# A first Mamba block whose bf16 parts are split by TensorE in PSUM, with the GpSimd groups moved

**Trace summary.** The page is one execution under the profiler, slowest core; times in us unless marked ns, Lnnn a source line. Parts: engine busy times, 40 slices in busy tenths (PEclk is TensorE's granted clock), DMA queues, the critical chain, the costliest instruction groups (busy, mean ns, idle before and its releaser), DMA issues.

```text
span 160.7 us, 1616 instructions; the slowest of 8 cores (156.7 to 160.7 us)
## 1 busy us (share of the span) xinstructions
PE 116.2 (72%) x455; PEld 66.9 (42%) x455; DVE 107.9 (67%) x292; ACT 76.1 (47%) x174; POOL 45.2 (28%) x66
## 2 busy tenths in 40 slices
PE   6519995259666987975999598949989751785820
PEld 1207564048442346841323196325553440564410
DVE  1412069999964724899966999769614398999451
ACT  3015475960007812899999941323330599800000
POOL 1130405999999640000028000000001025400010
PEclk9955559957999699999555555699999999598796
DMA  3997000000000000000000000000000000000000
GB/s 88 238 299 161 7 0 0 0 4 0 4 0 0 0 2 0 0 0 0 4 0 0 0 2 0 0 2 0 6 0 0 0 0 0 0 0 0 0 0 16
DMA packets 761, 3.35 MB, mean 21 GB/s; under 512 B 112, under 2 KB 176, under 8 KB 624
## 3 DMA queue, kind: packets, MB, share of 16 engines
q1 hardware_dynamic: 752, 3.25, 8.0%
HBM read 3.19 MB, written 0.07 MB: 20 GB/s over the span
## 4 chain that ended last, share of the span: by engine, by line
PE 36%; DVE 25%; issue 17%; ACT 10%; DMA 5%; POOL 2%; DVEq 1%; SPq 1%; POOLq 0%; ACTq 0%
DVE state_all L921 7%; DMA table_mid<-in_mid 5%; PE psum L584 5%; PE psum L529 4%; PE psum L539 3%; ACT decay L712 3%; DVE read_all L1000 3%; DVE top L965 3%; PE psum L520 3%; PE psum L575 3%; PE psum L515 2%; PE psum L405 2%; POOL state_all L291 2%; ACT above L755 2%; PE psum L436 1%
## 5 line engine op out<-in xcount | busy, mean ns | idle before, releaser
L436 PE MATMUL psum<-read_all,table_mid 128*128 128x256 f32 x64 | 19.9, 458 | 12.9 <-DVE read_all L928 12.8
L921 DVE TENSOR_TENSOR_SCAN state_all<-decay,state_all 128x1024 f32<-128x1024 f32 x8 | 21.2, 2655 | 0.6 <-ACT decay L712 0.4
L436 PEld LDWEIGHTS psum<-read_all,table_mid 128*128 128x128 f32 x64 | 13.7, 229 | 17.3 <-DVE read_all L928 15.4
L269 POOL TENSOR_TENSOR gn_rs<-gn_var,neg_half 64x1 f32<-64x1 f32 x4 | 2.2, 552 | 60.2 <-DVE gn_var L861 60.2
L755 ACT ACTIVATE above<-attn,neg_top 128x256 bf16<-128x256 f32 x42 | 18.4, 501 | 0.0
L965 DVE MAX8 top<-psum 128x8 f32<-128x256 f32 x42 | 15.2, 418 | 3.0 <-PE psum L539 3.0
L539 PE MATMUL psum<-above,push 128*128 128x256 bf16 x42 | 13.1, 359 | 4.9 <-ACT above L755 4.0
L388 PE MATMUL psum<-zeros 128*128 128x512 bf16 x49 | 15.2, 457 | 1.2 <-DVE zeros L1094 1.2
L291 POOL TENSOR_TENSOR state_all<-dtu,b_copy 128x1024 f32<-128x1024 f32 x4 | 11.5, 2874 | 10.1 <-DVE dtu L904 7.4
L712 ACT ACTIVATE decay<-dt,negA 128x255 f32<-128x255 f32 x32 | 13.2, 494 | 1.7 <-DVE dt L902 1.7
L708 ACT ACTIVATE negA<-negA 128x16 f32<-128x16 f32 x2 | 0.4, 216 | 22.4 <-DVE negA L884 22.4
(11 more groups left out here) (232 smaller groups left out, 229.8 us busy)
## 6 DMA issues: line engine op xcount, KB each, us to landing
table_late<-in_late SPq DMA_DIRECT2D x1, 1216.0 KB, 13.6
table_mid<-in_mid SPq DMA_DIRECT2D x1, 749.5 KB, 8.8
table_early<-in_early SPq DMA_DIRECT2D x1, 457.0 KB, 5.6
rows<-in_rows SPq DMA_DIRECT2D x1, 352.0 KB, 14.2
rows<-in_rows SPq DMA_DIRECT2D x1, 208.0 KB, 13.9
table_first<-in_first SPq DMA_DIRECT2D x1, 128.5 KB, 2.7
out<-out_sb SPq DMA_DIRECT2D x1, 64.0 KB, 2.0
```

The source lines that it names most:

```text
L436: ins = pe.matmul(bank(MAMBA_BANK["y"]), W["ident"], read[g][:, j, :], start=False, stop=(g == NCH - 1 and j == PER - 1))
L921: dve.tensor_tensor_scan(flat, decay[g][:].rearrange("p j t -> p (j t)"), flat, 0.0, ALU.mult, ALU.add).then_inc(m["scanned"], 1)
```

**Timings so far.**

- time, 3 runs: 160.6 us median (160.36 to 161.14)
- profiled execution, its own time: 162.44 us
- its span, slowest core (all 8: 156.7 to 160.7): 160.7 us
- busy: PE, DVE, ACT, POOL: 116.2, 107.9, 76.1, 45.2 us
- granted clock of TensorE, 8 to 24 us / 24 to 32 us: 0.50 / 0.92 to 0.93
- table mid: the transfer in the chain of waits ends at: 10.77 us
- first block: first of two GpSimd drives (L291): 2.35 us
- first block: last scan (L921), no GpSimd drive beside it: 42.33 us, 2.28 us long
- combining the weights (L484 to L489 on PE): 12.64 to 15.83 us
- GpSimd busy in 44 to 48, 48 to 52, 52 to 56 us: 3.92, 3.80, 2.54 us

**Reference program.**

```python
def mamba(x, ...):                       # L0: 4 chunks of DM=16 channels, DI=32; L2: DI=128
    xc, z = split(x @ W_in.T)
    xc = silu(causal_conv4(xc) + b_conv)
    x_dbl = xc @ W_xproj.T
    dt = softplus(x_dbl[..., :RK] @ W_dt.T + b_dt)
    Bm, Cm = x_dbl[..., RK:RK+NS], x_dbl[..., RK+NS:]      # NS = 16 states
    a = exp(dt[..., None] * -exp(A_log))
    bx = dt[..., None] * Bm[:, :, None, :] * xc[..., None]
    h_t = a_t * h_(t-1) + bx_t ;  y_t = sum_n h_t[n] * C_t[n]
    return ((y + xc * D_par) * silu(z)) @ W_outp.T
x = x + L0(_gn(x));  x = x + L1(_gn(x));  x = x + L2(_gn(x));  return x + L3(_gn(x))
```

**Change tried.** The rates exp(A_log) are no longer negated; the time step is kept as minus dt instead, and the ScalarE exponential of the rates moves from ahead of the normalisation to behind the logarithm. In the first block the remainders of B and C are formed by TensorE, which adds minus the rounded part into the PSUM bank; VectorE (B) and ScalarE (C) then only round out of PSUM. GpSimd has no part in splitting any more. GpSimd drives groups 2 and 3 instead of 1 and 3, in both Mamba blocks, and the order of spreads follows. The combining of weights moves from ahead of the first block's matmuls to the middle of its scan, and four keep-warm matmuls stand in its old place.

```diff
--- before.py
+++ after.py
...
 PADW = IMG + 2
 PER = 4
 NCH = NS // PER
-POOL_GROUPS = (1, 3)
+POOL_GROUPS = (2, 3)
 HALVES = 2
 GN_EPS = LN_EPS = BN_EPS = 1e-5
 LOG_CLIP = math.log(1e-12)
...
+        minus = sb("minus", [P, 2, P], BF16)
...
-        MAMBA_BANK = {"conv": 2, "gates": 3, "dt": 7, "parts": (4, 5), "y": 6, "combined": 6}
+        MAMBA_BANK = {"conv": 2, "gates": 3, "dt": 7, "parts": (4, 5), "b_parts": (4, 6), "y": 6, "combined": 7}
         B_BANK, C_BANK = {0: 0, 1: 2, 2: 0, 3: 0}, {0: 4, 1: 2, 2: 4, 3: 2}
-        B_ORDER = (1, 0, 3, 2)
+        B_ORDER = (0, 1, 2, 3)
...
+        def b_part(h):
+            return bank(MAMBA_BANK["b_parts"][h])
+
+        def c_part(h):
+            return psum[:, MAMBA_BANK["parts"][1], L * h:L * h + L]
...
-        def split_c_pool(pool, h):
-
-            m, third = MB, slice(96, P)
-            if h == 0:
-                pool.wait_ge(const["sel0"], 1)
-            else:
-                pool.wait_ge(m["pool_driven"], h)
-            pool.wait_ge(m["c_copied"], 1)
-            pool.wait_ge(m["c_high"], 1)
-            pool.tensor_tensor(left[64:P, 1, h, :], c_sb[64:P, h, :], split[64:P, 1, h, :], ALU.subtract).then_inc(m["c_left"], 1)
-            pool.wait_ge(m["c_left"], h + 1)
-            pool.tensor_copy(split[64:P, 1, h, :], left[64:P, 1, h, :]).then_inc(m["c_second"], 1)
-            pool.wait_ge(m["c_second"], h + 1)
-            pool.tensor_tensor(split[third, 1, h, :], left[third, 1, h, :], split[third, 1, h, :],
-                               ALU.subtract).then_inc(m["c_third"], 1)
...
-            for k in range(HALVES):
-                split_c_pool(pool, k)
-                pool.wait_ge(MB["c_third"], k + 1)
+            for k in range(len(POOL_GROUPS)):
                 drive_pool(pool, 0, k)
 
             pool.wait_ge(xs_ready[0]["low"], 1)
...
             pe.matmul(bank(MAMBA_BANK["dt"]), wdt[s], u[:], start=True, stop=True).then_inc(m["dt_ps"], 1)
             if s == 0:
                 pe.wait_ge(const["wparts"], 2 * HALVES)
-            for g in range(GROUPS[s]):
-                for h in range(SPLITS[s]):
-                    w = wparts[:, g, h, :] if s == 0 else W["l2_wBC"]
-                    ins = pe.matmul(psum[:, MAMBA_BANK["parts"][g], L * h:L * h + L], w, u[:], start=True, stop=True)
+                for h in range(HALVES):
+                    pe.matmul(b_part(h), wparts[:, 0, h, :], u[:], start=True, stop=True).then_inc(m["b_ps"], 1)
+                for h in range(HALVES):
+                    ins = pe.matmul(c_part(h), wparts[:, 1, h, :], u[:], start=(h == 0), stop=(h == HALVES - 1))
                 ins.then_inc(m["parts_ps"], 1)
+            else:
+                pe.matmul(bank(MAMBA_BANK["parts"][0]), W["l2_wBC"], u[:], start=True, stop=True).then_inc(m["parts_ps"], 1)
+
+        def subtract_b_pe(pe):
+
+            m = MB
+            pe.wait_ge(const["minus"], 2)
+            for h in range(HALVES):
+                pe.wait_ge(m["high"], h + 1)
+                pe.matmul(b_part(h), minus[:, 0, :], split[:, 0, h, :], start=False, stop=True,
+                          skip_group_check=True).then_inc(m["high_ps"], 1)
+            for h in range(HALVES):
+                pe.wait_ge(m["second"], h + 1)
+                pe.matmul(b_part(h), minus[:, 1, :], split[:, 0, h, :], start=False, stop=True,
+                          skip_group_check=True).then_inc(m["second_ps"], 1)
+
+        def subtract_c_pe(pe, step):
+
+            pe.wait_ge(MB[("c_high", "c_second")[step]], 1)
+            pe.matmul(bank(MAMBA_BANK["parts"][1], P, HALVES * L), minus[:, step, :], split[:, 1], start=False, stop=True,
+                      skip_group_check=True).then_inc(MB["c_ps"], 1)
 
         def spread(pe, s, which, n, out):
 
...
             m = MB
             pe.wait_ge(const["sel0" if s == 0 else "sel2"], 1)
             pe.wait_ge(m["sz"], nth(s, "sz", 1))
+            if s == 0:
+                subtract_b_pe(pe)
             wait_split_pe(pe, s, 1)
+            spread_group(pe, s, 0, 0, B_BANK[0])
+            if s == 0:
+                subtract_c_pe(pe, 0)
             spread_group(pe, s, 0, 1, B_BANK[1])
-            spread_group(pe, s, 0, 0, B_BANK[0])
+            if s == 0:
+                subtract_c_pe(pe, 1)
 
             pe.wait_ge(const[f"diag{s}"], 1)
             if s == 0:
-                pe.wait_ge(combined_sb, 1)
+                wait_split_pe(pe, s, HALVES)
             pe.matmul(bank(MAMBA_BANK["y"]), diag_D[s][:], u[:], start=True, stop=False)
             if s == 0:
-                pe.wait_ge(m["left"], HALVES)
                 pe.wait_ge(m["c_third"], 1)
             spread_group(pe, s, 1, 0, C_BANK[0])
-
+            pe.wait_ge(m["driven"], nth(s, "driven", 1))
+            spread_group(pe, s, 0, 2, B_BANK[2])
+            pe.wait_ge(m["driven"], nth(s, "driven", 2))
+            spread_group(pe, s, 1, 1, C_BANK[1])
+            if s == 0:
+                combine_pe(pe)
             pe.wait_ge(m["b_copied"], nth(s, "b_copied", 1))
-            spread_group(pe, s, 1, 1, C_BANK[1])
-            pe.wait_ge(m["driven"], nth(s, "driven", 1))
-            if s == 0:
-                wait_split_pe(pe, 0, HALVES)
             spread_group(pe, s, 0, 3, B_BANK[3])
             sum_states(pe, s, 0, 0)
-            pe.wait_ge(m["b_copied"], nth(s, "b_copied", 2))
-            spread_group(pe, s, 0, 2, B_BANK[2])
-            if s == 0:
-                pe.wait_ge(m["c_third"], HALVES)
             spread_group(pe, s, 1, 2, C_BANK[2])
             sum_states(pe, s, 0, 1)
             pe.wait_ge(m["read"], nth(s, "read", 2))
...
         def combine_pe(pe):
 
             at = MAMBA_BANK["combined"]
-            pe.wait_ge(loaded["mid"], 16)
+            pe.wait_ge(MB["v"], 1)
...
             keep_warm(pe, 5, 2)
             pe.wait_ge(LN["a"]["sq"], 1)
             pe.matmul(bank(1, 64), W["mean64"], sq[:], start=True, stop=True).then_inc(LN["a"]["var"], 1)
-            combine_pe(pe)
+            keep_warm(pe, 5, 4)
             mamba_in_pe(pe, 0)
             mamba_scan_pe(pe, 0)
             tail_pe(pe)
...
             act.wait_ge(n["log"], 1)
             act.activation(out[:], log[:], ACT.Exp, scale=-0.5).then_inc(n["rstd"], 1)
 
+        def c_parts(first):
+            return psum[first:P, MAMBA_BANK["parts"][1], 0:HALVES * L].rearrange("p (h t) -> p h t", h=HALVES)
+
+        def minus_act(act):
+
+            act.wait_ge(const["minus0"], 1)
+            act.wait_ge(loaded["mid"], 16)
+            for k, first in enumerate((64, 96)):
+                act.activation(minus[first:P, k, :], W["ident"][first:P], ACT.Copy, scale=-1.0).then_inc(const["minus"], 1)
+
         def mamba_in_act(act, s):
             m = MB
             act.wait_ge(m["conv"], nth(s, "conv", 1))
...
             act.activation(w_v[:], e_v[:], ACT.Identity, bias=one_col[:]).then_inc(m["w"], 1)
             act.wait_ge(m["w"], nth(s, "w", 1))
             act.activation(ln_w[:], w_v[:], ACT.Ln).then_inc(m["ln"], 1)
-            if s == 0:
-                act.wait_ge(m["parts_ps"], 2)
-                parts = bank(MAMBA_BANK["parts"][1], P, HALVES * L).rearrange("p (h t) -> p h t", h=HALVES)
-                act.copy(c_sb[:], parts).then_inc(m["c_copied"], 1)
-                act.copy(split[:, 1], parts).then_inc(m["c_high"], 1)
-
-        def decay_rates_act(act, s):
+            rates_act(act, s)
+            if s == 0:
+                act.wait_ge(m["parts_ps"], 1)
+                act.copy(split[:, 1], c_parts(0)).then_inc(m["c_high"], 1)
+                act.wait_ge(m["c_ps"], 1)
+                act.copy(split[64:P, 1], c_parts(64)).then_inc(m["c_second"], 1)
+
+        def rates_act(act, s):
             act.wait_ge(MB["alog"], nth(s, "alog", 1))
-            act.activation(negA[s][:], negA[s][:], ACT.Exp).then_inc(MB["expA"], 1)
+            act.activation(rates[s][:], rates[s][:], ACT.Exp).then_inc(MB["expA"], 1)
 
         def decays_act(act, s, g):
             for j in range(PER):
-                ins = act.activation(decay[g][:, j, 1:L], dt[:, 1:L], ACT.Exp, scale=negA[s][:, PER * g + j:PER * g + j + 1])
+                ins = act.activation(decay[g][:, j, 1:L], minus_dt[:, 1:L], ACT.Exp, scale=rates[s][:, PER * g + j:PER * g + j + 1])
             ins.then_inc(MB["decays"], 1)
 
         def copy_b_act(act, s, g):
...
 
         def mamba_scan_act(act, s):
             m = MB
-            copy_b_act(act, s, 1)
             act.wait_ge(m["dt"], nth(s, "dt", 1))
-            act.wait_ge(m["negA"], nth(s, "negA", 1))
+            act.wait_ge(m["expA"], nth(s, "expA", 1))
             if s == 0:
                 act.wait_ge(const["decay"], NCH)
             decays_act(act, s, 0)
+            if s == 0:
+                act.wait_ge(m["c_ps"], 2)
+                act.copy(split[96:P, 1], c_parts(96)).then_inc(m["c_third"], 1)
             decays_act(act, s, 1)
+            copy_b_act(act, s, 2)
+            decays_act(act, s, 2)
```

(87 more changed lines are left out.)

1 line of the change is left out of this document (removed).

**After the run.** The edit saved 1.1% of the run time.

The change makes the kernel 1.1% faster: 159.23 us median of 4 runs (158.77 to 159.91), against 160.87 us (160.36 to 161.78, 4 runs) for the kernel before. The ratio is 0.9887, with a 95% interval of 0.9858 to 0.9916. I had predicted 154.6 us. In all that follows a ratio and its interval leave out runs in which the chip was in its slower state (two of seven runs of one kernel and three of ten of another), while medians and ranges are over all runs.

The account below looks back on a forecast made before the run. One chain in the first Mamba block was taken to bound the kernel: normalisation, convolution, dt, then VectorE's unbroken drives, scans and reads. 160.6 - 4.9 (first block) - 1.1 (second) = 154.6 us, range 152.4 to 157.4.

Parts of the forecast that it names:

- Step 1: First Mamba block, up to the first scan: without the table wait it starts at about 23.5 us instead of 29.25, 5.7 us earlier.
- step 5: Second normalisation (gn_rs): GpSimd's weight preparation lets it move up by only about 3.1 + 2 = 5.1 us, not 6.
- Step 2: Whole kernel: gains of 4.9 and 1.1 us, read from profile rows, were subtracted from a time of 160.6 us.
- Step 3: Across the eight cores: the forecast had no term for which core sets the time afterwards, so nothing.
- Step 4: First block's scans: first scan, 3.25 us beside a GpSimd drive, loses that drive; 0.5 to 1 us more, partly returned later.
- the ways to end slower: Strongest: half-clock TensorE lets the combining delay group 3's spread, copy and drive, making GpSimd's preparation last; about 161.5 us.
- Step 6: Second Mamba block: the copy ahead of the decays goes, first scan's 0.40 us wait and 2.95 us duration shrink; about 1.1 us.

**Why the prediction was wrong.**

**The main cause of the measured outcome.** The kernel is faster because the first normalisation no longer waits for the mid table. With that wait taken from the kernel before and nothing else changed it took 159.25 us (ratio 0.9875, 0.9846 to 0.9904), the 159.23 us of the whole change (0.9887). With the wait put back and all the rest of the change kept it took 161.66 us (1.0025, 0.9999 to 1.0051). The direction, and this mechanism, were forecast rightly. The size was not: 6.0 us were forecast and 1.6 us came. The forecast had two terms. The one for the first block, 4.9 us up to the second normalisation, measured 2.1 us in the mean of the eight cores; the one for the second Mamba block, 1.1 us, measured 0.1. Of the 4.4 us that are missing these are 2.8 and 1.0, and the last 0.6 is that the mean core gained 2.2 us and the timed slowest one 1.6.

**Step 1, missed in size: the first scan starts 5.7 us earlier.** The 4.9 us are this gain, held down by the cap of 5.1 us that step 5 is about. I read the wait for the table, 3.93 us of idle TensorE, on the slowest core of one execution. The slowest core of before and that of after seem to bear it out (29.25 to 23.85 us, 5.4 us), but they are two different cores, 7 and 5. And core 7 was the one where the table landed last: the first use of it stood at 10.8 us, on the seven others at 8.6 to 10.2. Over the eight cores norm (the instruction that writes the normalised input) moved from 12.24 to 10.09 us, by 2.15, and the first scan by 3.47 us. When the wait was put back the slowest core idled 2.08 us for it. That is 5.7 - 3.5 = 2.2 us less than forecast.

That the scan of the slowest core of after stood close to the forecast 23.5 us was luck. I had let it follow from a floor: the subtractions of B stand behind the selection matrices sel0, ready at 18.0 us on the core that I read. sel0 was ready at 15.8 to 17.3 us, and the subtractions waited for it on two cores only, 2 and 4 (1.27 and 2.35 us), which were among the quickest. On the five cores with the late ends TensorE had not yet delivered B by then (both halves were rounded at 18.0 to 18.7 us), and their first scans started at 23.85 to 25.3 us.

**Step 2, wrong: one core's gain taken from the timed median.** I took a gain seen on a core with a span of 160.7 us, in an execution of 162.44 us, from a median of 160.6 us. In 19 later timed runs of the kernel before, the slowest core had a median span of 159.4 us. The timed number is the slowest of eight cores, whoever that is. How late the table is on the latest core differs too: GpSimd's first use of it stood at 10.8 us there in this execution, and at 9.6 to 10.7 in those of the seven other kernels.

**Step 3, wrong: who sets the time afterwards.** The forecast put this at nothing. The early gain is largest on cores where the first matmuls ran at their short durations. In the profiled execution of the kernel after, the time from the first convolution matmul to u (the activated convolution) was 1.20, 1.20 and 1.75 us on three cores and 2.14 to 2.15 on five; the three ended at 154.1, 154.6 and 154.6 us, the five at 156.0 to 157.3. The time is that of the five. Without any keep-warm matmul ahead of the convolution all eight took 2.14 to 2.15, the mean span rose by 1.0 us to 157.0, and the time stayed at 159.55 us (0.9895, 0.9854 to 0.9937). In the kernel before all eight took 2.14 to 2.18. The Trainium skill, on its page "TensorE: Matmul & The Clock Gate", in the section on the clock gate, says that the moment of warming up differs from run to run for the same kernel. What the traces here show is a difference between the cores of one execution, three to five; each kernel has one trace. What decides which core is quick stays open.

**Step 4, wrong in sign: from the first scan to y2.** I had expected 0.5 to 1 us more here, as the first scan no longer runs beside a GpSimd drive. It does shorten, from 3.25 to 2.29 us, but the second grows from 2.65 to 3.22, and the stretch from the first scan to y2 (the product of the summed states with the gate) grows from 18.2 to 19.0 us in the mean of the cores. The four scans together became 0.4 us shorter. But TensorE, at the lower clock in 28 to 36 us on the slowest core, now has the combining in the middle (29.56 to 32.76 us), and VectorE waits 1.0 to 1.2 us around the third group's C, where it waited for nothing before; its wait for the last sums, 1.49 us before, is 1.7 in the mean and 2.49 on the slowest core. I had named the delay by the combining among the ways to end slower, but priced it at GpSimd's drive and not at TensorE's queue. With the wait for the table put back and all the rest kept, the way from norm to the first scan was 1.3 us shorter than before (14.14 against 15.46) and the way from there to y2 1.4 us longer (19.58 against 18.18). With the wait and the combining moved but the splitting and the groups of before, the kernel took 158.70 us (0.9844, 0.9823 to 0.9866), and y2 of the first block came at 42.94 us in the mean, 0.3 us before that of the whole change; it too had the combining in mid-scan, so the combining alone does not explain the longer stretch.

**Step 5, did not bind: GpSimd's preparation caps the gain at 5.1 us.** GpSimd was idle for 2.20 us before the root of the second group normalisation on the slowest core, so its preparation held nothing up. The cap was not right in itself either. I had GpSimd's last drive end 2 us sooner; in the mean it ended 0.9 us later (37.8 against 36.9 us), and the preparation 0.5 us sooner. With the 3.65 us that GpSimd was idle there before in the mean, the cap was 4.1 us. The gain, 2.1 us, never came near it.

**Step 6, wrong: 1.1 us in the second Mamba block.** Its first scan starts 0.5 us sooner after the third normalisation (8.66 instead of 9.12 us in the mean) and takes 2.29 instead of 2.95, and the second takes 2.33 instead of 3.13. The third scan takes 4.10 us, where it took 2.29, as GpSimd's second drive starts 0.40 us ahead of it. From the normalisation to the product with the gate the block takes 27.35 us instead of 27.44. I saw the collision that goes and not the one that comes: the four scans of the slowest core took 10.65 us before and 11.00 after.

What stays open: the splitting in PSUM and the new groups were never alone in a run. Together they bring nothing that the time shows: with the wait put back they win 1.3 us ahead of the first scan (0.5 of it by the combining that was moved along with them) and lose 1.4 behind it, and the one kernel with the new splitting and the old groups (0.9921, 0.9882 to 0.9961) also had its combining in another place. What made the last sums slow on some cores (waits of 2.2 to 3.3 us where 1.49 is usual, in either Mamba block and in several of the kernels) is open too. In the profiled executions the stretch from y2 of the first block to the second normalisation took 11.5 us before and 12.05 after in the mean, with most cores near 11.1 before and near 12.2 after; in the other kernels it varied from 10.8 to 12.6 between the cores of one execution, and I don't ascribe it to the change.

**What to carry to other kernels.**

Before a wait for a transfer is priced, read it on all the cores: the slowest core of one execution can be the one with the worst luck, and here it showed 3.9 us of waiting where norm gained 2.2 in the mean of the eight. Taken away waits on the path pay (1.2% for moving three small instructions); work taken off one engine and given to another pays only if that engine's queue has room at that place, so follow who waits for TensorE when a block of matmuls is moved into a scan. When an engine's order changes, write down which of its long instructions now start just ahead of the other engine's, not only which ones no longer do.

**What the runs showed of the hardware.**

In these traces a VectorE scan and a GpSimd multiply of 128x1024 values, both on SBUF, slow each other one way only. In the kernel with GpSimd's groups put back to 1 and 3, a scan that started 0.37 us ahead took 2.28 us and the multiply 4.08; on another core of the same execution a scan that started 0.39 us behind took 4.11 us and the multiply 2.36. The Trainium skill, on its page "SBUF — State Buffer", in the section on the two separate sides, calls the port pair that the two engines share "an exclusive lock, not a bandwidth split", given to whichever starts first, for an instruction with two SBUF inputs against a GpSimd instruction that reads SBUF. The trace agrees, in who is slowed and within 0.2 us in how far: a full block would make the late scan 2.28 + (29.93 + 2.36 - 30.32) = 4.25 us long (4.11 measured) and the late multiply 2.36 + (29.84 + 2.28 - 30.21) = 4.27 us (4.08). The same sum gives 3.35 us for the second scan of the kernel after on core 5, whose drive ran from 27.28 to 29.64 us (3.22 measured).

The granted clock in the records was no guide to the speed of the early matmuls. Cores 1 and 2 of the kernel after, which ended at 156.4 and 154.1 us, both show 1.00 for 8 to 16 us (views by windows, columns as above, core 1 and then core 2):

```profile
8.00:16.00 8.00, 7.34 (x16) 2.99 (x15) 1.34 (x4) 3.99 (x9) 3.54 (x13) 1.00 0.74 218
```

```profile
8.00:16.00 8.00, 5.39 (x22) 3.10 (x20) 2.67 (x7) 6.56 (x12) 3.61 (x13) 1.00 0.73 217
```

yet the same four convolution matmuls took 2.05 us on core 1 and 1.10 us on core 2, and 2.04 us on core 5, where 0.50 was recorded. Three more cores (3, 6 and 7) show 1.00 beside 2.04 to 2.05 us. So for these early matmuls the durations sort the cores and the record doesn't; later, in 28 to 36 us, record and durations agree. The Trainium skill, on its page "TensorE: Matmul & The Clock Gate", in the section on seeing it yourself, warns that the records of the gate have been seen to be unreliable on trn2. These rows agree with that warning, if the durations are taken for the clock, which no run here shows by itself.
